# The square sums of a linear attention: each product streams 96 copies of a column of ones instead of one

## The chip, the cores and the metric

The kernel runs on the 8 cores of one Trainium2 chip. Every core works on its own two sequences of the batch of 16, and no core waits for another. The metric is the device time of the slowest core, in microseconds. In the profile PE is TensorE (PEld its weight loads), DVE VectorE, ACT ScalarE, POOL GpSimd and SP the engine that issues the transfers.

## The reference

Four blocks follow one another, each added to its input and normalized: a softmax attention, a gated feed-forward network, a linear attention with a recurrent state, and a second feed-forward network on 4-bit weights. The change is in the third block, and there in the norm of the queries and keys of each of 16 key heads:

```
def _l2norm(x):
    return x * lax.rsqrt(jnp.sum(x * x, axis=-1, keepdims=True) + 1e-06)
...
q = _l2norm(q) * scale
k = _l2norm(k)
...
def step(state, xs):
    state = state * jnp.exp(g_t)[..., None, None]
    kv_mem = jnp.einsum('bhvk,bhk->bhv', state, k_t)
    delta = (v_t - kv_mem) * beta_t[..., None]
    state = state + jnp.einsum('bhk,bhv->bhvk', k_t, delta)
    o_t = jnp.einsum('bhvk,bhk->bhv', state, q_t)
```

`x` has 128 features per head, and the sum runs over them.

## The kernel before, in words

`linear_attention` does the third block. It holds features on the 128 partitions and the 512 tokens of a core along the row, so the sum over the features of a token is a sum over partitions, and TensorE makes it. The block is a loop over the 16 key heads, written out head by head. Each engine has its own order of work, given by hand in a function `step(n)`, and the engines meet at semaphores. In step n four heads are under way: `ahead` prepares head n+1 (projection, convolution, norm, key matrices), `now` inverts a triangular matrix for head n in seven levels (`level_left`, `level_right`: many products of 64 columns in 16 bits), `solving` solves for head n-1 (products of 128 columns) and makes its gate (`gate`: products of 512 columns), `output` projects head n-2.

The square sums are one small link of `ahead`. POOL squares the convolved keys and queries into `qk_squares` (L1093). TensorE's `sums(m, which)` (L1680) then makes four products, one for each 128 tokens: the 128x128 block of squares is the weight, the column of ones `c["one"]` is what streams, and the result is a column of 128 sums in a column of the bank `PB[which]` of PSUM. Since the numbers are 32-bit floats, every such product is two passes in the trace, each with a weight load of its own: 8 passes for the keys, 8 for the queries, 256 for the kernel. ACT's `norm_of` (L1252) takes the four columns out of the bank and adds a small number, POOL raises them to the power -1/2 (L1101), and `rk_cast` spreads the result for the keys. In TensorE's `step`, the two calls stand around one level of the inversion:

```
solving(carried)
ahead(sums, 0)
now(level_right, 2)
ahead(sums, 1)
solving(first, 1)
now(level_left, 3)
solving(gate, 0)
```

The bank of the sums is the bank that held the projection of the same head; `sums` waits until the convolution has read it, and nobody else writes into it before `rk_cast`, which waits for `norm_of`.

Of the kernel before, what the change touches and what calls it, by code (L numbers as in the profile page):

```python
# [11 lines left out]
P = 128  # L12
# [8 lines left out]
ACT = mybir.ActivationFunctionType  # L21
# [5 lines left out]
class Norm:  # L27
# [5 lines left out]
    def __init__(self, ctx, nc, name, tiles, groups=1, strided=False):  # L33
        def sb(what, shape):
            return ctx.enter_context(nc.sbuf_tensor(f"{name}_{what}", shape, F32))

        self.tiles, self.groups, self.strided = tiles, groups, strided
        self.stats = sb("stats", [P, groups, tiles, 6])
        self.mv = sb("mean_var", [P, groups, tiles, 2])
        self.var = sb("var_eps", [P, groups, tiles])  # L40
        self.rstd = sb("rstd", [P, groups, tiles])

        names = "var_steps rstd_done xn_done xn_turned high_kept low_kept".split()
        self.s_step, self.s_rstd, self.s_xn, self.s_turned, self.s_high, self.s_low = (ctx.enter_context(nc.semaphore(f"{name}_{n}")) for n in names)
# [746 lines left out]
class Decays:  # L791
# [4 lines left out]

    def __init__(self, ctx, nc, c, XT, w_ab, ab_rows, bank, spare, nbeta, NT, scratch):
        self.nc, self.c, self.XT, self.bank, self.nbeta, self.NT = nc, c, XT, bank, nbeta, NT
        self.tmp = spare[:, 0, 0:4 * NT * 32].rearrange("p (k t h) -> p k t h", k=4, t=NT)
        self.cols = spare[:, 1, 0:NT * 32]  # L800
        self.turned = ctx.enter_context(nc.sbuf_tensor("decay_rows", [P, P], F32))
        self.w, self.row = w_ab, ab_rows
        self.scratch, self.s_scratch = scratch
        self.s = {k: ctx.enter_context(nc.semaphore("s_ab_" + k)) for k in ("projected", "scalar", "vector", "cast", "turned", "kept")}
        self.ab = bank[:, 0, 0:NT * 64].rearrange("p (t n) -> p t n", n=64)
        self.first = bank[:, 1:3, :].rearrange("p b (j t) -> p (b j) t", j=2)

    def sync_store(self, sp):

        sp.wait_ge(self.s["kept"], 1)  # L810
        for tt in range(self.NT):
            sp.dma_start(self.scratch[tt // 2, :, tt % 2, :], self.turned[tt * 32:tt * 32 + 32, :]).then_inc(self.s_scratch, 16)
# [76 lines left out]
def linear_attention(nc, c, X, XT, XH, XL, scratch, w_in, w_out, taps, first_loads, MP2, moves, NH, NP, next_weights):  # L889
# [9 lines left out]

    N = NH  # L900
    NT = 4 * NP
    with ExitStack() as ctx:
        def sb(name, shape, dt=F32):
            return ctx.enter_context(nc.sbuf_tensor(name, shape, dt))

        def sem(name):
            return ctx.enter_context(nc.semaphore(name))

        bank = ctx.enter_context(nc.psum_tensor("delta_banks", [P, 8, 512], F32))
# [9 lines left out]
        sq = sb("qk_squares", [P, 2, 512])  # L919
        norm = sb("qk_norm", [P, 8])  # L920
# [38 lines left out]
        s = {k: sem("s_" + k) for k in names}  # L959
# [3 lines left out]
        YB, XB, WB, PB = 0, (1, 2), 3, (4, 5, 6, 7)  # L963
# [16 lines left out]

        def keys_bank(m, b, part):
            return (YB, WB)[part] if m == 0 and b else PB[K + part]

        narrow = [slice(k * 64, k * 64 + 64) for k in range(4)]

# [214 lines left out]
        def _(act):  # L1200
            a = nc.scalar
# [47 lines left out]

            def norm_of(m, which):  # L1250
                act.wait_ge(s["ss_done"], m * 2 + which + 1)
                a.activation(norm[:, 4 * which:4 * which + 4], bank[:, PB[which], 0:4], ACT.Identity, bias=c["eps6"][:, 0:1]).then_inc(s["norm_done"], 1)  # L1252

            def keep_v(m, half):
                act.wait_ge(s["v_turned"], m * 2 + half + 1)
# [58 lines left out]
            def front():  # L1314
                decays.scalar_row(act)
                scale_out(0, K)
                decays.scalar_exp(act)
                decays.scalar_log(act)
                scale_out(0, Q)
                decays.scalar_decays(act)  # L1320
                a.preload_act_table(ACT.Silu)
                silu(0, K)
                scale_out(0, V0)
                silu(0, Q)
                decays.scalar_rows(act)
                norm_of(0, 0)
                scale_out(0, V1)
                norm_of(0, 1)
                kqv_high(1)
                silu(0, V0)  # L1330
                silu(0, V1)

            def step(n):
# [15 lines left out]
                now(keep_x, 2)  # L1349
                now(keep_t, 2)  # L1350
                ahead(norm_of, 0)
                ahead(norm_of, 1)
                solving(keep_first, 1)
# [42 lines left out]
        def _(dve):  # L1396
# [29 lines left out]
            def matrices(m, b):  # L1426

                dve.wait_ge(s["kk_done"], m * 2 + b + 1)
                if b == 0:
                    dve.wait_ge(s["scanned"], m * 4 + 4)  # L1430
                    if m >= 3:
                        dve.wait_ge(s["o_done"], (m - 2) * 2)
                for part in range(2):
                    v.tensor_tensor(MP2[:, m % 3, 2 * b:2 * b + 2, part, :], bank[:, keys_bank(m, b, part), 0:384].unsqueeze(1).to_broadcast([P, 2, 384]),  # L1434
                                    D[:, 2 * b:2 * b + 2, :], ALU.mult).then_inc(s["mp_done"], 1)
# [226 lines left out]
        def _(pe):  # L1662
            t = nc.tensor
# [16 lines left out]
            def sums(m, which):  # L1680

                pe.wait_ge(s["sq_done"], m * 2 + which + 1)
                pe.wait_ge(s["conv_done"], m * 4 + K + which + 1)
                for tt in range(4):
                    last = t.matmul(bank[:, PB[which], tt:tt + 1], sq[:, which, tt * P:tt * P + P], c["one"][:, 0:1], start=True, stop=True)
                last.then_inc(s["ss_done"], 1)

            def rk_cast(m):
# [17 lines left out]
            def keys(m, b):  # L1706
                if b == 0:
                    pe.wait_ge(s["k_unit"], m + 1)
                    pe.wait_ge(s["norm_done"], m * 2 + 2)
                    pe.wait_ge(s["silu_done"], m * 4 + Q + 1)  # L1710
                elif m:
                    pe.wait_ge(s["mp_done"], m * 4 + 2)
                else:
                    pe.wait_ge(decays.s["kept"], 1)
                o = b * 256
                for r, rhs in ((0, kn[:, :]), (1, cv[:, Q, :])):
                    to = keys_bank(m, b, r)
                    t.matmul(bank[:, to, 0:256], kn[:, o:o + P], rhs[:, o:o + 256], start=True, stop=True)
                    last = t.matmul(bank[:, to, 256:384], kn[:, o + P:o + 256], rhs[:, o + P:o + 256], start=True, stop=True)  # L1719
                last.then_inc(s["kk_done"], 1)  # L1720
# [91 lines left out]
            def front():  # L1812
                project(0, K)
                decays.tensor_project(pe)
                project(0, Q)
                decays.tensor_cast(pe)
                decays.tensor_turn(pe)
                project(0, V0)
                project(0, V1)
                for b in range(2):  # L1820
                    sums(0, b)
                rk_cast(0)
                for b in range(2):
                    keys(0, b)
# [56 lines left out]
            def step(n):  # L1881
# [14 lines left out]
                now(level_left, 2)  # L1896
# [6 lines that stand above are left out]
# [51 lines left out]
def program(nc, a, out, NB=16, NH=16):  # L1954
    NT = 2 * NB
    with ExitStack() as ctx:
# [41 lines left out]
        with ExitStack() as own:  # L1998

            matrices = own.enter_context(nc.sbuf_tensor("delta_matrices", [P, 3, 4, 2, 384], F32))  # L2000
            assert (NH - 1) % 3 == 0
            scales = matrices[:, 1:3, :, :, :].rearrange("p a k b t -> p (a k b t)").rearrange("p (m n) -> p m n", m=3)
            s_scales = own.enter_context(nc.semaphore("f1_scales_loaded"))

            s_first = own.enter_context(nc.semaphore("f1_gate_up_scales_loaded"))

            moves = [[(scales[16 * g:16 * g + 16, k, :], a[n][g:g + 1, :].to_broadcast([16, 2048]), s_scales if n == "sd" else s_first) for g in range(8)]
                     for k, n in enumerate(("sg", "su", "sd"))]
            linear_attention(nc, c, X, XT, XH, XL, scratch, a["w_in"], a["w_out"], a["taps"], (w_kqv, w_high, w_low, taps, w_ab, ab_rows), matrices, moves,
                             NH, NB // 2, (values[:, 0:2, :, :], scales, s_first, 16 * 16))  # L2010
            gated_ffn(nc, "f1", c, X, XT, XH, XL, values[:, 0:2, :, :], values[:, 2, :, :], (scales, s_scales, 16 * 8), [P] * 16, ACT.Gelu_apprx_tanh, None, None, None,
                      True, out, s_out, ready=(w_high, w_low))
# [71 lines left out]
```

## Time and profile before

| | |
|---|---|
| runs of the kernel before, slowest core | 777.73, 781.43, 785.8 us; median 781.43 us |
| profiled execution, its own time | 786.79 us |
| its span on the slowest core (core 1) | 785.1 us |
| spans of the eight cores | 768.9 to 785.1 us |
| mean granted clock of TensorE, core by core | 0.924 to 0.941 |
| busy on core 1: PE, PEld, DVE, ACT, POOL | 699.4, 599.3, 587.6, 437.4, 371.9 us |

The span is the time from the first to the last instruction of a core; the device time is a little longer. The granted clock is the share of TensorE's full clock that the chip let through: 1.00 in a row is 2.4 GHz, 0.50 is 1.2 GHz, and a row between the two covers stretches of both. PE counts as busy while a product is in flight, whether many columns stream or one.

### The profile page before, as it was taken

The numbers are of one execution on the slowest core, as the hardware profiler recorded it, in microseconds if no ns is written. First come the engines' busy times: TensorE is split into PE (matmuls) and PEld (weight loads), VectorE is DVE, ScalarE is ACT, GpSimd is POOL, SyncE is SP. The second block draws the span as 40 slices with busy tenths as digits, with TensorE's granted clock in tenths as the row PEclk, the third lists the DMA queues.
The fourth block names the chain that finished last, engine by engine and source line by source line (L and its number), as shares of the span: only waits on it lengthen the run. The fifth ranks groups of instructions, "written<-read, shape, count | busy, mean of one in ns | idle before, by whom it ended". The sixth has DMA issues, their size and how long they took to land. (4 is left out here: it accounts for less than half of the span.)

```text
span 785.1 us, 16041 instructions; the slowest of 8 cores (768.9 to 785.1 us)
## 1 busy us (share of the span) xinstructions
PE 699.4 (89%) x6185; PEld 599.3 (76%) x6185; DVE 587.6 (75%) x1097; ACT 437.4 (56%) x987; POOL 371.9 (47%) x365
## 2 busy tenths in 40 slices
PE   5999595588999999999999999999999988849996
PEld 4666384467888888888888888888888877737885
DVE  2654245877898989989899898998989874465554
ACT  1323352455666766766667666676765665424441
POOL 2322242543274564745747456474564543325540
PEclk9956797878999999999999999999999999968998
DMA  8700001112112031020210203203021014800000
GB/s 250 227 3 0 1 1 28 31 42 68 32 51 83 1 83 61 23 82 1 83 54 29 82 2 82 62 22 82 2 82 42 14 29 73 116 1 0 2 1 28
DMA packets 22987, 38.36 MB, mean 49 GB/s; under 512 B 4800, under 2 KB 11008, under 8 KB 22144
## 3 DMA queue, kind: packets, MB, share of 16 engines
q1 hardware_dynamic: 22912, 37.34, 18.1%
q8 instruction: 50, 0.82, 0.5%
q14 instruction: 25, 0.20, 0.1%
HBM read 36.74 MB, written 0.59 MB: 48 GB/s over the span
## 5 line engine op out<-in xcount | busy, mean ns | idle before, releaser
L1407 DVE SCALAR_TENSOR_TENSOR conv_out<-delta_banks,taps_head,conv_out 128x510 f32<-128x510 f32 (+2 forms) x192 | 139.5, 739 | 6.3 <-ACT conv_out L1211 4.3
L1524 DVE TENSOR_TENSOR y<-delta_banks,c_level 128x512 f16<-128x512 f32 x112 | 77.3, 690 | 27.4 <-PE delta_banks L1791 25.4
L1109 POOL TENSOR_TENSOR y_cols_low<-XT,y_cols_high 128x1024 fp32r<-128x1024 f32 x14 | 33.2, 2370 | 79.5 <-ACT y_cols_high L1235 79.5
L1434 DVE TENSOR_TENSOR delta_matrices<-delta_banks,decay 128x768 f32<-128x768 f32 x64 | 58.2, 953 | 16.5 <-PE delta_banks L1719 15.2
L1307 ACT ACTIVATE x<-delta_banks 128x512 f16<-128x512 f32 x80 | 47.6, 595 | 30.0 <-PE delta_banks L1809 29.9
L1677 PE MATMUL delta_banks<-XT_high,w_kqv_high 128*128 128x512 f32 x128 | 56.4, 440 | 6.0 <-PEq L520 3.5
L1211 ACT ACTIVATE conv_out<-delta_banks,taps_head 128x512 f32<-128x512 f32 x64 | 43.9, 685 | 27.9 <-PE delta_banks L1677 27.9
L1808 PEld LDWEIGHTS delta_banks<-y,t 128*128 128x128 f16 x640 | 45.0, 103 | 16.5 <-issue 9.7
L1808 PE MATMUL delta_banks<-y,t 128*128 128x64 f16 x640 | 52.1, 198 | 3.5 <-DVE y L1524 3.1
L1419 DVE TENSOR_TENSOR_SCAN decay<-decays_spread,decay_seeds 128x256 f32<-128x256 f32 x60 | 55.1, 918 | 0.0
L1312 ACT ACTIVATE t<-delta_banks 128x512 f16<-128x512 f32 x80 | 48.2, 602 | 11.1 <-PE delta_banks L1809 11.1
L1677 PE MATMUL delta_banks<-XT_high,w_kqv_low 128*128 128x512 f32 x128 | 51.8, 405 | 0.0
L1677 PE MATMUL delta_banks<-XT_low,w_kqv_high 128*128 128x512 f32 x128 | 51.7, 404 | 0.0
L1809 PE MATMUL delta_banks<-t,y 128*128 128x64 f16 x640 | 51.4, 198 | 0.0
L1248 ACT ACTIVATE conv_out<-conv_out 128x512 f32<-128x512 f32 x64 | 41.3, 645 | 16.0 <-DVE conv_out L1407 16.0
L1093 POOL TENSOR_TENSOR qk_squares<-conv_out 128x512 f32<-128x512 f32 x32 | 33.3, 1040 | 29.1 <-ACT conv_out L1248 29.1
L1150 POOL TENSOR_SCALAR_AFFINE_SELECT m<-delta_matrices 128x512 f16<-128x512 f32 x32 | 19.6, 637 | 57.0 <-DVE delta_matrices L1434 57.0
L1736 PE MATMUL delta_banks<-w_out_high,y_cols_high 128*128 128x256 f32 x128 | 38.7, 302 | 8.6 <-DVE y_cols_low L1491 4.5
L1828 PE MATMUL delta_banks<-w_solved,delta_matrices 128*128 128x128 f32 x256 | 36.5, 285 | 9.5 <-DVE w_solved L1546 9.5
L1809 PEld LDWEIGHTS delta_banks<-t,y 128*128 128x128 f16 x640 | 43.9, 101 | 0.2
L1101 POOL TENSOR_TENSOR qk_rnorm<-qk_norm,c_mhalf 128x4 f32<-128x4 f32 x32 | 33.6, 1052 | 20.1 <-ACT qk_norm L1252 20.1
L1828 PEld LDWEIGHTS delta_banks<-w_solved,delta_matrices 128*128 128x128 f32 x256 | 31.1, 191 | 13.0 <-DVE w_solved L1546 12.9
(249 smaller groups left out, 2247.3 us busy)
## 6 DMA issues: line engine op xcount, KB each, us to landing
w_kqv_head<-in_w_in SPq DMA_DIRECT2D x16, 512.0 KB, 7.2
decays_spread<-decay_scratch SPq DMA_DIRECT2D x15, 512.0 KB, 6.2
w_z_head<-in_w_in SPq DMA_DIRECT2D x16, 256.0 KB, 3.1
w_out_head<-in_w_out SPq DMA_DIRECT2D x16, 256.0 KB, 6.5
up_words<-in_pg SPq DMA_DIRECT2D x1, 1024.0 KB, 9.5
up_words<-in_pu SPq DMA_DIRECT2D x1, 1024.0 KB, 12.8
up_words<-in_pd SPq DMA_DIRECT2D x1, 1024.0 KB, 14.1
delta_matrices<-in_sg SPq DMA_DIRECT2D x8, 128.0 KB, 5.7
```

Of the source, the lines that this page charges most:

```text
L1211: a.activation(cv[:, ct, :], bank[:, PB[ct], :], ACT.Copy, scale=cw[:, m % 2, ct, 3:4]).then_inc(s["conv_scaled"], 1)
L1248: a.activation(cv[:, ct, :], cv[:, ct, :], ACT.Silu).then_inc(s["silu_done"], 1)
L1307: a.activation(halves(flat(X16), lv, 0), packed(bank[:, XB[0], :], lv), ACT.Copy).then_inc(s["x_kept"], 1)
L1312: a.activation(halves(flat(T16), lv, 1), packed(bank[:, XB[1], :], lv), ACT.Copy).then_inc(s["t_kept"], 1)
L1407: v.scalar_tensor_tensor(acc[:, :, lag:256], raw[:, :, 0:256 - lag], cw[:, m % 2, ct, 3 - lag:4 - lag], acc[:, :, lag:256], ALU.mult, ALU. ...
L1419: v.tensor_tensor_scan(D[:, k, 0:256], by[:, k, :], seed[:, k, 0:256], 0.0, ALU.mult, ALU.add)
L1434: v.tensor_tensor(MP2[:, m % 3, 2 * b:2 * b + 2, part, :], bank[:, keys_bank(m, b, part), 0:384].unsqueeze(1).to_broadcast([P, 2, 384]), D ...
L1524: v.tensor_tensor(Y16[:, lv, :, :].rearrange("p g (b two s) -> p g b two s", two=2, s=1 << lv)[:, :, :, 0, :], bank[:, YB, :].rearrange("p ...
L1677: ins = t.matmul(bank[:, PB[ct], :], a[:, kk, ct * P:ct * P + P], b[:, kk, :], start=kk == 0 and k == 0, stop=kk == 1 and k == 2)
L1808: t.matmul(packed(bank[:, XB[0], o:o + 64], lv), T16[:, g, blocks[k]], halves(Y, lv, 0), start=True, stop=True)
L1809: last = t.matmul(packed(bank[:, XB[1], o:o + 64], lv), Y, halves(T16[:, g, blocks[k]], lv, 1), start=True, stop=True)
L1828: last = t.matmul(bank[:, to, blocks[k]], lhs(k), rhs[:, blocks[k]], start=True, stop=True)
```

## The change

The column of ones is read 96 times side by side, so that a product streams 96 columns and writes 96 equal columns of sums. The four products of a call now fill 384 columns of the bank instead of 4, and ACT takes every 96th of them. The number of instructions on each engine, their order and their waits stay the same.

```diff
+    COPIES = 96
...
+        def sums_bank(which):
+
+            return bank[:, PB[which], 0:4 * COPIES].rearrange("p (t n) -> p t n", t=4)
...
-                a.activation(norm[:, 4 * which:4 * which + 4], bank[:, PB[which], 0:4], ACT.Identity, bias=c["eps6"][:, 0:1]).then_inc(s["norm_done"], 1)
+                a.activation(norm[:, 4 * which:4 * which + 4], sums_bank(which)[:, :, 0], ACT.Identity, bias=c["eps6"][:, 0:1]).then_inc(s["norm_done"], 1)
...
-                    last = t.matmul(bank[:, PB[which], tt:tt + 1], sq[:, which, tt * P:tt * P + P], c["one"][:, 0:1], start=True, stop=True)
+                    last = t.matmul(sums_bank(which)[:, tt, :], sq[:, which, tt * P:tt * P + P], c["one"][:, 0:1].to_broadcast([P, COPIES]), start=True, stop=True)
```

## Rows read from the trace of the kernel before

**Rows 1.** Cores: span and mean granted clock.

```profile
core 0: 768.9 us, clock 0.941
core 1: 785.1 us, clock 0.925
core 2: 778.6 us, clock 0.924
```

**Rows 2.** The page: granted clock in 40 equal slices, in tenths.

```profile
PEclk9956797878999999999999999999999999968998
```

**Rows 3.** Core 1, from sums to sums: stretch, length, busy by engine (instructions), clock, DMA.

```profile
227.12:260.64 33.52, 32.75 (x322) 28.85 (x321) 30.33 (x49) 22.40 (x54) 19.18 (x19) 0.95 0.18 48
260.64:292.74 32.10, 31.23 (x322) 27.77 (x321) 29.25 (x49) 22.41 (x54) 18.73 (x19) 1.00 0.20 51
292.74:324.81 32.07, 31.19 (x322) 27.75 (x321) 29.25 (x49) 22.40 (x54) 18.73 (x19) 1.00 0.14 50
324.81:356.94 32.13, 31.25 (x322) 27.77 (x321) 29.27 (x49) 22.40 (x54) 18.76 (x19) 1.00 0.19 51
356.94:390.44 33.50, 32.75 (x322) 28.83 (x321) 30.33 (x49) 22.40 (x54) 19.21 (x19) 0.95 0.17 48
390.44:423.74 33.30, 32.79 (x322) 29.00 (x321) 30.07 (x49) 22.40 (x54) 18.73 (x19) 0.95 0.16 49
...
455.81:489.38 33.57, 32.81 (x323) 28.91 (x322) 30.35 (x49) 22.41 (x55) 19.22 (x19) 0.95 0.18 49
...
585.65:619.14 33.49, 32.74 (x322) 28.82 (x321) 30.34 (x49) 22.11 (x54) 19.20 (x19) 0.95 0.12 33
```

**Rows 4.** The same twelve heads in one stretch, on cores 2 and 0.

```profile
213.50:607.99 394.49, 385.50 (x3842) 341.02 (x3841) 357.87 (x577) 268.54 (x637) 226.69 (x217) 0.97 0.30 48
213.79:604.64 390.85, 381.01 (x3842) 337.57 (x3841) 355.21 (x577) 268.58 (x637) 225.73 (x217) 0.98 0.18 49
```

**Rows 5.** Core 1: stretches around two falls of the clock, and an early one.

```profile
224.86:230.29 5.43, 5.34 (x67) 4.83 (x65) 5.40 (x11) 4.09 (x9) 4.08 (x5) 1.00 0.00 0
230.29:233.71 3.42, 3.42 (x20) 2.54 (x21) 3.38 (x5) 1.16 (x4) 3.34 (x2) 0.50 0.00 0
233.71:237.12 3.41, 3.41 (x36) 3.07 (x33) 3.04 (x6) 2.54 (x5) 0.98 (x2) 1.00 0.00 0
622.83:626.24 3.41, 3.41 (x25) 2.69 (x24) 2.90 (x5) 1.21 (x4) 0.58 (x1) 0.50 0.00 0
172.27:182.51 10.24, 7.68 (x76) 6.48 (x76) 8.58 (x15) 2.69 (x5) 2.43 (x2) 0.50 0.04 14
```

**Rows 6.** Core 1, in order of time: start, length, what, count [idle before].

```profile
226.12 0.97 PEld L1828 LDWEIGHTS delta_banks<-w_solved,delta_matrices 128*128 128x128 f32 x8
226.14 1.14 PE L1828 MATMUL delta_banks<-w_solved,delta_matrices 128*128 128x128 f32 x8
...
228.38 0.97 PEld L1685 LDWEIGHTS delta_banks<-c_one,qk_squares 128*128 128x128 f32 x8
228.41 1.03 PE L1685 MATMUL delta_banks<-c_one,qk_squares 128*128 128x1 f32 x8
...
229.30 0.64 PE L1828 MATMUL delta_banks<-v_less_rounded,t_last 128*128 128x128 f32 x4
...
230.02 0.42 ACT L1252 ACTIVATE qk_norm<-delta_banks,c_eps 128x4 f32<-128x4 f32 x2
```

**Rows 7.** Groups of PE by line and form: busy, mean ns, idle before.

```profile
L1685 PE MATMUL delta_banks<-c_one,qk_squares 128*128 128x1 f32 x256 | 31.8, 245 | 0.4 <-POOL qk_squares L1093 0.4
...
L1718 PE MATMUL delta_banks<-conv_out,k_unit 128*128 128x256 f32 x64 | 19.6, 388 | 0.0
...
L1719 PE MATMUL delta_banks<-conv_out,k_unit 128*128 128x128 f32 x64 | 12.5, 278 | 0.0
```

**Rows 8.** PE groups in 230.29:233.71 (clock 0.50), then in 294.81:300 (clock 1.00).

```profile
L1776 PE MATMUL delta_banks<-XT_low,w_z_high 128*128 128x512 f32 x2 | 1.3, 632 | 0.0
...
L1776 PE MATMUL delta_banks<-XT_low,w_z_high 128*128 128x512 f32 x3 | 1.2, 393 | 0.0
```

## The prediction, as it was put on record

> **What bounds the kernel now.** I read the cores first, then the clock along the span, then the head loop of the linear attention cut from sums to sums, and only then single instructions.
>
> The cores do the same work and differ by 16 us in span [rows 1]. The slowest, core 1, spends one stretch at half clock in the first block, which the third and fourth digit of the clock row show [rows 2]; the change doesn't touch that block. The head loop fills the middle of the span, nearly all at full clock. Cut from one head's sums to the next, it has two lengths and nothing between: about 32.1 us where the clock reads 1.00, about 33.5 us where it reads 0.95 [rows 3]. In a clean head PE is busy 31.2 of 32.1 us, DVE 29.25, ACT 22.4, POOL 18.7 [rows 3]: TensorE's own chain sets the pace, DVE is close behind, and TensorE's clock shows in the length at once.
>
> The 0.95 is one fall to half clock. On core 1 it reads 1.00 up to 230.29, 0.50 for 3.42 us, then 1.00 again [rows 5]. What the engine did before it: eight passes of the sums from 228.41, products of 128 columns at 229.30, a few small ones, and the fall [rows 6]. The engine did not pause: PE is busy 5.34 of the 5.43 us ahead of the fall [rows 5]. But a busy PE in a sum streams one column per weight load. Each fall of the loop that I looked at begins shortly after the end of a pair of sums: on core 1 in five of twelve heads, and a sixth after the last pair [rows 3, 5]. Other heads' sums are not followed by one. So the sums are the likely cause, but not a sufficient one; what decides between the heads the rows don't tell.
>
> What a fall costs: the gate's 512-column products run in it and take 632 ns instead of 393 [rows 8]. The mean of the five heads with a fall is 33.48 us, of the three clean ones shown 32.10, so **1.38 us** each [rows 3].
>
> **The change, part by part.**
>
> 1. *The added columns.* 256 passes get 95 more columns [rows 7]. In the group of sums the eight weight loads take 0.97 us and the next group starts 0.89 us after the first pass; eight passes with 128 columns, in the same number format, take the same 0.97 us of loads and end after 1.14 us instead of 1.03 [rows 6]. So a pass of 128 columns fits beside a weight load, and 96 fit better. Price on PE: **0**; from above 0.11 us for each of 32 calls, 3.5 us, if the tail of every group held up the next. From below there is no direct gain, as the loads remain.
>
> 2. *The later end of the sums.* The column sums reach PSUM at most 0.11 us later. ACT begins to take them at 230.02, 0.58 us after the end of the group at 229.44, because it is busy with other things [rows 6]. That covers the delay: 0. Should the cover be gone, POOL's power and the spreading of the key norm are late next, and the price would be those same 0.11 us a head, at most 1.8 us.
>
> 3. *ACT's read of every 96th column.* No row shows four values read with such a step. The bound from below is 0, from above a second 0.21 us for each call (the pair takes 0.42 [rows 6]), 6.7 us of ACT over 32 calls. ACT has about 9.7 us free in every head [rows 3], so I take 0 on the path.
>
> 4. *The clock.* This is the term that decides. With 96 columns the sums stream like the 128-column products beside them, which fill most of the head. Bound from below: the falls stay, 0. From above: all loop falls go. I take the upper end, because the loop has nothing else that streams so little for so long, and because heads without a fall show that the rest of the loop keeps the full clock by itself. On core 1 that is six falls x 1.38 = **8.3 us**. As a check with whole stretches: twelve clean heads are 385.2 us; core 2 takes 394.49, core 0 390.85 [rows 4], so they would gain 9.3 and 5.7 us. Every core gains, hence the slowest one too, whichever it is.
>
> 5. *The first heads.* The pipeline is not full there, and PE does pause: in the fall at 172.27 it is busy 7.68 of 10.24 us and DVE 8.58 [rows 5]. Filled sums may shorten this fall. Lower bound 0; upper bound, at the loop's rate of 1.38 us per 3.42 us of half clock, 4.1 us. I take 0, as DVE is the busier engine there and the pauses remain.
>
> Sum on the profiled execution: span 785.1 - 8.3 = 776.8, with the 1.7 us around the span (786.79 - 785.1) 778.5 us, or 0.9894 of it. The profiled execution lies 0.7% above the median of the runs, 781.43; 0.9894 of the median is **773 us**. Core 1's early stretch at half clock was perhaps not there in the fastest run, but the gain does not depend on it.
>
> By the Trainium skill, "TensorE: Matmul & The Clock Gate", section "Why this matters for your kernels", the clock drops mid-kernel when TensorE stands idle between bursts of products. By that rule the sums, in which PE does not stand idle, could not bring a fall, and filling them would give nothing. The rows speak against it here: PE is busy 98% of the time ahead of the fall.
>
> **The rivals.**
>
> - *The falls stay.* Busy-ness as the profile counts it is unchanged; if the clock follows that, or a pause elsewhere in the head, streamed columns do nothing. For it: seven of the twelve heads on core 1 have the same sums and no fall. Against it: the place of the falls just behind the sums, and the busy PE. Time: 781 us, chance 0.10. This is also the case in which the change doesn't do what it is made for.
> - *Half of them stay*, because the stretch around the sums still streams little on the small products of the inversion. Time: 781.4 - 4.1 = 777 us, chance 0.06. For it only that the falls follow the pair by a varying distance.
> - *Slower.* The columns are one address read 96 times. If such a read takes two steps per column, a pass is no longer hidden behind its load. A column costs (388 - 278) / 128 = 0.86 ns by the mean durations of 256 and 128 columns [rows 7], so 96 take 82 ns, beside about 111 ns from pass to pass (0.89 us by 8). Doubled, they take 165 ns: 54 ns more for each of 256 passes, 13.8 us on TensorE's chain. With the falls gone that is 781.4 - 8.3 + 13.8 = 787 us. It decides from 143 ns a pass on, where 256 x 32 ns eat the 8.3 us. Against it: nothing in the trace shows such a read as slow. Chance 0.04.
>
> **How the numbers follow.** The forecast, all or nearly all loop falls gone, has a chance of 0.80, and the predicted time is its own: 773 us. The measurement can tell about 1% from no change. The forecast is itself 1.06% of gain, from 5.7 us (about four falls, core 0) to 9.3 us (about seven, core 2), plus up to 4.1 us of the first heads and less up to 3.5 us of hidden columns: I give 0.51 to over 1% and 0.29 to under it. To the second go the falls that stay (0.10), half of them (0.06) and half of the slower case (0.02). Over 1% slower gets the other half and something unforeseen: 0.04. Faster therefore 0.51, the same 0.45, slower 0.04.
>
> The range: its low end is 781.4 - 9.3 - 4.1 = 768, and 2 us lower since the runs shown spread by 0.5% to either side; the high end is the case in which the falls stay, 781.4 us. From 766 to 782 us.
>
> **What would show each step.** Right: every head of the loop at 1.00 and about 32.1 us on all cores; no stretch of 0.50 between the third head and the end of the loop; the gate at about 393 ns everywhere; eight passes of sums in at most 1.14 us, with the next group starting 0.9 us after the first. Step 3 shows in the duration of ACT's `norm_of`, step 5 in the stretch of the first three heads. Wrong would be heads of 33.5 us that remain, falls that move to another place of the head, clean heads longer than 32.1 us (the columns on the path), or a new bound of DVE that keeps a head at 32.1 us or more for another reason. A slowest core that is held up by a stretch at half clock outside the loop would blur the sum without touching the mechanism.

## The result, and the profile after

| | before | after |
|---|---|---|
| runs, slowest core | 775.5, 777.73, 781.43, 785.8 us | 767.33, 767.84, 768.51, 768.83 us |
| median | 779.58 us | 768.17 us |
| profiled execution, its span | 786.79, 785.1 us | 768.51, 766.8 us |
| falls to half clock in the head loop, 8 cores, 104 heads | 43 | 0 |

The ratio is 0.9866, with a 95% interval from 0.9833 to 0.9898: 11.4 us between the medians. Forecast were 773 us, in a range from 766 to 782. A "fall" is a stretch at 0.50 that begins between the sums of the fourth head and 6 us behind the last sums; the heads counted are the thirteen from the fourth on, on each core. All 43 falls of before begin 3.05 to 3.74 us after the first pass of a head's sums. Where a ratio below leaves out runs of a kernel (826.64 us of the kernel before; 781.31 and 843.52 us of the changed one), cores of one die had run them at a lower clock than the other die.

The cores after, span and mean granted clock (before: [rows 1]):

```profile
core 0: 762.5 us, clock 0.954
core 1: 763.2 us, clock 0.954
core 2: 765.1 us, clock 0.954
core 3: 766.8 us, clock 0.952
```

They differ by 4 us instead of 16. The clock row of the page, which answers to [rows 2], has nines from the tenth slice to the thirty-fifth:

```profile
PEclk9998886789999999999999999999999999959998
```

The next view answers to [rows 3, 4]. It shows core 3, the slowest, from sums to sums: stretch, length, busy time of PE, PEld, DVE, ACT and POOL with instructions, clock, DMA. Two heads of the loop come first, then all twelve together, the rest of the span, and the first three heads.

```profile
215.49:247.57 32.08, 31.27 (x323) 27.80 (x321) 29.24 (x49) 22.41 (x55) 18.75 (x19) 1.00 0.33 51
247.57:279.66 32.09, 31.27 (x322) 27.78 (x321) 29.27 (x49) 22.39 (x54) 18.75 (x19) 1.00 0.29 51
...
215.49:600.57 385.08, 375.30 (x3842) 333.65 (x3841) 350.94 (x577) 268.58 (x637) 224.85 (x217) 1.00 0.30 49
600.57:766.80 166.23, 137.12 (x1018) 121.05 (x1016) 95.22 (x178) 72.94 (x174) 62.96 (x60) 0.91 0.19 29
131.22:215.49 84.27, 66.75 (x633) 56.27 (x632) 68.05 (x109) 47.19 (x100) 38.86 (x41) 0.90 0.30 52
```

Every head has the length of a clean head of before, at 1.00. Twelve of them take 385.08 us; before, core 2 took 394.49 and core 0 390.85 [rows 4]. The number of instructions is the same as there, 3842 on PE.

The line of the sums, now L1690, and ACT's read of them, L1257, over the whole span: operation, count, shortest/median/longest ns, first and last start, form.

```profile
L1690 PEld LDWEIGHTS delta_banks<-c_one,qk_squares x256: 186/192/192, 131.0 to 602.7; 128*128 128x128 f32 x128
L1690 PE MATMUL delta_banks<-c_one,qk_squares x256: 243/275/350, 131.2 to 602.8; 128*128 128x96 f32 x128
...
L1257 ACT ACTIVATE qk_norm<-delta_banks,c_eps x32: 263/266/275, 132.3 to 603.6; 128x4 f32<-128x4 f32 x32
```

The same place as in [rows 6], one head of core 3 in order of time:

```profile
248.88 0.97 PEld L1690 LDWEIGHTS delta_banks<-c_one,qk_squares 128*128 128x128 f32 x8
248.91 1.11 PE L1690 MATMUL delta_banks<-c_one,qk_squares 128*128 128x96 f32 x8
...
249.80 0.64 PE L1833 MATMUL delta_banks<-v_less_rounded,t_last 128*128 128x128 f32 x4
...
250.47 0.42 ACT L1257 ACTIVATE qk_norm<-delta_banks,c_eps 128x4 f32<-128x4 f32 x2
```

The loads take 0.97 us as before, the group ends 0.08 us later, and the next group starts 0.89 us after the first pass, as before. ACT's pair takes the same 0.42 us.

### The profile page after: what moved, and what is told of

Read it like the earlier page. It is cut to its first block and busy times, and to the rows that moved or that the text cites. A ratio compares the mean times of both kernels' runs of the same rounds, so it can differ in the third digit from the quotient of the medians.

```text
span 766.8 us, 16041 instructions; the slowest of 8 cores (762.5 to 766.8 us)
## 1 busy us (share of the span) xinstructions
PE 679.9 (89%) x6185; PEld 586.9 (77%) x6185; DVE 583.5 (76%) x1097; ACT 437.5 (57%) x987; POOL 370.4 (48%) x365
## 5 line engine op out<-in xcount | busy, mean ns | idle before, releaser
L1813 PEld LDWEIGHTS delta_banks<-y,t 128*128 128x128 f16 x640 | 42.4, 99 | 15.9 <-issue 8.3
L1813 PE MATMUL delta_banks<-y,t 128*128 128x64 f16 x640 | 49.7, 194 | 4.4 <-DVE y L1529 4.0
L1814 PE MATMUL delta_banks<-t,y 128*128 128x64 f16 x640 | 49.2, 194 | 0.0
L1814 PEld LDWEIGHTS delta_banks<-t,y 128*128 128x128 f16 x640 | 41.6, 98 | 0.2
```

Source lines behind the costliest of these rows:

```text
L1813: t.matmul(packed(bank[:, XB[0], o:o + 64], lv), T16[:, g, blocks[k]], halves(Y, lv, 0), start=True, stop=True)
L1814: last = t.matmul(packed(bank[:, XB[1], o:o + 64], lv), Y, halves(T16[:, g, blocks[k]], lv, 1), start=True, stop=True)
```

## The experiments

Theory A in the expectations is the prediction's own: what TensorE streams around the sums sets the clock behind them.

### Fewer copies: how much filling does it take?

```diff
-    COPIES = 96
+    COPIES = 8
```

> 8 copies instead of 96. Theory A (the clock falls because the pair of sums streams few columns, and more columns at this place hold it by degrees): falls remain in the loop, fewer than the 4 to 7 a core of the kernel before, about 2 to 4 of twelve heads; 771 to 777 us. Rival B (any width over one column is enough, for instance because a product of one column is a form of its own): no fall in the loop, 767 to 769 us. Rival C (the fall count is luck of the run and the columns do nothing): 4 to 7 falls, 775 to 786 us.

Measured: 771.73 us, ratio 0.9904 (0.9869 to 0.9939); 8 falls in 104 heads, spread as 0, 2, 0, 1, 1, 2, 0 and 2 over the cores. These are fewer than the 2 to 4 a core that I expected from theory A; rivals B and C, with no falls and with as many as before, are out. Two heads of core 7, the columns as above:

```profile
218.10:251.60 33.50, 32.75 (x323) 28.83 (x322) 30.30 (x49) 22.39 (x55) 19.16 (x19) 0.95 0.20 48
251.60:283.70 32.10, 31.22 (x323) 27.76 (x322) 29.25 (x49) 22.42 (x55) 18.73 (x19) 1.00 0.21 51
```

Where a fall remains it costs what it cost before, 1.40 us. Seven more columns in each of a head's 16 passes take away 35 of 43 falls. So, from one profile of each, the share of the heads with a fall goes down by degrees with the columns streamed; eight copies are neither too few to matter nor enough.

```diff
-    COPIES = 96
+    COPIES = 24
```

> 24 copies instead of 96. Theory A: no or hardly any fall in the loop, clean heads of 32.1 us, 767 to 770 us; the gain does not need passes that stream as long as their weight load lasts. Rival D (the passes have to stream for most of the time of their load, as 96 columns do): falls remain in a third of the heads or more, 772 to 780 us.

Measured: 770.94 us, ratio 0.9894 (0.9834 to 0.9954), 0 falls, so rival D is out. The loop takes 385.0 to 385.6 us on all cores, as with 96; the longest, on core 2:

```profile
213.31:598.87 385.56, 374.99 (x3842) 333.21 (x3841) 351.19 (x577) 268.80 (x637) 225.12 (x217) 1.00 0.27 49
```

The four runs lie at 766.78, 767.68, 774.21 and 774.66 us; in the profiled one, the last, two of the cores had a lower clock in the last block, with all heads clean. This belongs to another part of the kernel (last section).

The keys' sums alone, with 96 columns for the keys and one for the queries:

```diff
-                    last = t.matmul(sums_bank(which)[:, tt, :], sq[:, which, tt * P:tt * P + P], c["one"][:, 0:1].to_broadcast([P, COPIES]), start=True, stop=True)
+                    to, n = sums_bank(which)[:, tt, :], COPIES if which == 0 else 1
+                    last = t.matmul(to[:, 0:n], sq[:, which, tt * P:tt * P + P], c["one"][:, 0:1].to_broadcast([P, n]), start=True, stop=True)
```

> 96 copies for the sums of the keys, one for those of the queries. Theory A: the two calls with the small products between them are one thin stretch of about 2 us; filling half of it is enough: no or hardly any fall in the loop, 767 to 770 us. Rival E (each call is thin enough by itself): falls remain behind the sums of the queries in about as many heads as before, 774 to 782 us.

Measured: 771.14 us, ratio 0.9898 (0.9841 to 0.9954), 0 falls, loop 384.9 to 385.3 us; again two cores had a lower clock in the last block of the profiled execution. One filled call of the two is enough, and rival E is out: the queries' eight passes of one column bring no fall by themselves. The loop on core 0:

```profile
213.27:598.46 385.19, 375.26 (x3843) 333.63 (x3842) 351.14 (x577) 268.82 (x637) 225.10 (x217) 1.00 0.26 49
```

### The same columns in another place of the head

The sums have one column again, and eight products of 96 columns whose results nobody reads (16 passes, as many as the sums have) stand in front of the head's first key matrices:

```diff
-                    last = t.matmul(sums_bank(which)[:, tt, :], sq[:, which, tt * P:tt * P + P], c["one"][:, 0:1].to_broadcast([P, COPIES]), start=True, stop=True)
+                    last = t.matmul(sums_bank(which)[:, tt, 0:1], sq[:, which, tt * P:tt * P + P], c["one"][:, 0:1], start=True, stop=True)
...
+                if b == 0:
+                    for tt in range(8):
+                        t.matmul(bank[:, PB[Q], 384:384 + COPIES], kn[:, tt % 4 * P:tt % 4 * P + P], c["one"][:, 0:1].to_broadcast([P, COPIES]), start=True, stop=True)
```

> The sums stream one column again; eight added products of 96 columns a head (16 passes), whose results are read by nobody, stand ahead of the first key matrices. Theory A: the falls behind the sums stay, 4 to 7 of twelve heads a core, with 1.3 to 1.5 us each; every head is longer by 16 passes x 0.111 us = 1.8 us, in all 800 to 815 us. Rival F (what counts is how many columns a head streams in all): no falls in the loop, all heads alike at 33.9 us, about 797 us.

Measured: 802.55 us in its one run, 42 falls in 104 heads. A head without and one with a fall, core 1, the same columns:

```profile
219.56:253.00 33.44, 32.68 (x339) 29.50 (x337) 29.26 (x49) 22.53 (x55) 18.72 (x19) 1.00 0.29 49
321.09:355.89 34.80, 34.16 (x338) 30.53 (x337) 30.34 (x49) 22.54 (x54) 19.20 (x19) 0.95 0.22 47
```

As many falls as before, each begun 3.04 to 3.74 us after the first pass of a head's sums (before: 3.05 to 3.74). So it matters where the columns stream, not how many a head has, and rival F is out. In the head of core 1 that starts at 219.56 the added passes come 12 us behind the sums:

```profile
231.67 2.00 PE L1723 MATMUL delta_banks<-c_one,k_unit 128*128 128x96 f32 x16
233.51 0.41 PE L1726 MATMUL delta_banks<-k_unit 128*128 128x256 f32 x1
```

They give a second answer. They hold TensorE for 1.84 us (231.67 to 233.51), yet a clean head grew by 1.3 us, from 32.1 to 33.44, and not by the 1.8 that I expected. TensorE had some 0.5 us to give away at this place of a clean head.

### Half the passes

In the 32-bit format each product is two passes. With squares and ones written in the rounded 32-bit format that other tiles of the kernel use already, it is one, here with 128 copies (the line in which POOL writes the rounded one is left out):

```diff
-    COPIES = 96
+    COPIES = 128
...
+        sqr = sb("qk_squares_r", [P, 2, 512], F32R)
+        one_r = sb("one_r", [P, 1], F32R)
...
-                g.tensor_tensor(sq[:, which, :], cv[:, K + which, :], cv[:, K + which, :], ALU.mult).then_inc(s["sq_done"], 1)
+                g.tensor_tensor(sqr[:, which, :], cv[:, K + which, :], cv[:, K + which, :], ALU.mult).then_inc(s["sq_done"], 1)
...
-                    last = t.matmul(sums_bank(which)[:, tt, :], sq[:, which, tt * P:tt * P + P], c["one"][:, 0:1].to_broadcast([P, COPIES]), start=True, stop=True)
+                    last = t.matmul(sums_bank(which)[:, tt, :], sqr[:, which, tt * P:tt * P + P], one_r[:, 0:1].to_broadcast([P, COPIES]), start=True, stop=True)
```

> The squares and the ones are written in the rounded 32-bit format, so that a product is one pass instead of two, with 128 copies: 8 passes and 8 weight loads a head fewer. Theory G (TensorE's own chain sets the length of a head): heads of 32.1 - 8 x 0.111 = 31.2 us, 16 x 0.9 = 14 us less, 753 to 757 us, if no falls come back; a thin stretch half as long should not bring them back. Rival H (DVE's order or a wait between engines holds the head): heads stay within 0.3 us of 32.1, 763 to 768 us.

Measured: 767.76 us, ratio 0.9851 (0.9822 to 0.988), 0 falls. The changed kernel itself, run beside it on the same chip, gave 768.12 us, ratio 0.9848 (0.9819 to 0.9877), 0 falls:

> The changed kernel once more, for its own spread beside the next three. Theory A: no fall in the loop on any core; 767 to 769 us in most runs. What the runs of the kernels with 24 copies and with the keys alone suggest besides: now and then two cores stay at half clock through the whole last block, which makes a run 772 to 775 us; if that belongs to the fewer columns, it will not be seen here, if it is luck, it will in some run.

A head of the rounded version, core 3:

```profile
213.78:245.88 32.10, 30.57 (x315) 26.97 (x314) 29.24 (x49) 22.42 (x54) 18.71 (x19) 1.00 0.32 51
```

PE has 0.7 us less to do and the head is as long as before. The waits show where it went. PE's waits for others between 250 and 500 us on core 3: the rounded version, then the changed kernel (line waited at, releaser, us in total, times, longest).

```profile
PE delta_banks L1836 <- DVE w_solved L1554: 5.3, 8, 0.7
PE delta_banks L1836 <- ACT v_less_rounded L1298: 4.1, 7, 0.6
PE delta_banks L1784 <- DVE conv_out L1415: 1.1, 7, 0.2
```

```profile
PE delta_banks L1833 <- DVE w_solved L1551: 5.3, 8, 0.7
```

The second and third waits are new: 5.2 us in seven heads, the 0.7 us that were saved in each. TensorE reached the next group earlier and stood there until ACT and DVE had its operands. DVE's longest waits in the same stretch, here in the rounded version, come to 8.4 and 7.7 us in the changed kernel too:

```profile
DVE y L1532 <- PE delta_banks L1799: 8.4, 8, 1.1
DVE delta_matrices L1442 <- PE delta_banks L1727: 7.7, 8, 1.0
```

So theory G is out and rival H holds: the sums don't lie on the path that sets a clean head.

The same half of the passes, now thin: the edit just shown, with 2 copies instead of 128. Against the changed kernel the line of the copies becomes:

```diff
-    COPIES = 96
+    COPIES = 2
```

> Squares and ones in the rounded format, one pass a product as in the run with 128 copies, but only 2 columns in each: the thin stretch of a call is four passes (about 0.45 us) instead of eight (0.9 us), and nothing fills it. Theory A (the stretch in which TensorE streams hardly any columns makes the falls, by degrees): the shorter stretch makes fewer falls, between the 43 of 104 heads of the kernel before and the 8 of 8 copies: 5 to 20; heads without a fall 32.1 us, with one 33.5 us. Theory J (a fall needs the thin products at all, however short the stretch): falls in about 40 of 104 heads. Theory K (the rounded format, not the filled columns, ended the falls in the run with 128 copies): 0 falls. Device time about 768 us with no falls, 770 to 775 us with 5 to 20, about 779 us with 40.

Measured: 781.45 us in its one run, beside 780.72 us of the kernel before; 46 falls in 104 heads. Theory K is out: the format alone ends no fall. Theory J had the number right, yet its rule, however short the stretch, fails in the run with the keys alone filled: eight thin passes a head were left there, as many as here, and no head fell. At first sight the run also speaks against theory A, since the thin passes take half as long. The order of time on core 3 says otherwise:

```profile
247.80 0.58 PE L1693 MATMUL delta_banks<-one_r,qk_squares_r 128*128 128x2 f32 x4
...
248.74 0.58 PE L1693 MATMUL delta_banks<-one_r,qk_squares_r 128*128 128x2 f32 x4
249.99 0.66 PE L1836 MATMUL delta_banks<-v_less_rounded,t_last 128*128 128x128 f32 x4 [0.67 <-ACT v_less_rounded L1298]
```

From the start of the pair to the next 128-column group it is 2.19 us here and 2.18 us before (227.12, where the first stretch of [rows 3] begins, to 229.30 in [rows 6]). ACT's operand pins the far end, so the passes that were saved became 0.67 us in which PE stood. In those 2.2 us the sums stream as little as before, and the clock falls as often. My expectation of 5 to 20 falls was wrong: I took the passes for the length of the stretch. The reading that the pause did here what the saved passes did before fits, but rests on this run alone. The pause by itself brings no fall: the 128 copies have one like it (0.6 us, in the waits above) and no fall.

### Filling the idle stretches of the drain

Behind the last head the block drains, and there TensorE does stand idle. 37 products of 512 columns whose results nobody reads, into banks that are free there, were put where it waits:

```diff
                 y_turn_last(0)
+                filler(WB, 17)
                 out_product_last(0)
                 y_turn_last(1)
+                filler(WB, 11)
                 out_product_last(1)
                 for u in range(2):
                     after.tensor(nc, pe, X, after_banks[u], c["ident"], u, True)
+                    if u == 0:
+                        filler(YB, 9, yH)
```

> The changed kernel, and in the drain of the linear attention 37 products of 512 columns whose result nobody reads, put where TensorE waits (17, 11 and 9 ahead of the three last waits). Theory I (the drain's half clock, 20 us long, costs time because products and the first ones of the last block run in it): no stretch of 0.50 from about 668 to 690, the last out products 0.12 us apart instead of 0.21, 3 to 5 us less, 763 to 766 us. Rival J (the drain waits for DVE, ACT and POOL, and the clock there costs nothing, or the added products come late and hold up the chain): 767 us or more.

Measured: 764.28 us, ratio 0.9836 (0.9769 to 0.9903), against 768.12 of the changed kernel on the same chip; three of its four runs lie within 0.7 us of each other, one at 774.72, in which two cores of one die took 772 and 773 us (last section). In the profile the part behind the last sums takes 163.1 to 163.5 us instead of 166.1 to 166.8; on core 2:

```profile
599.29:762.60 163.31, 142.06 (x1055) 124.60 (x1053) 95.20 (x178) 72.95 (x174) 63.03 (x60) 0.96 0.17 30
```

In the changed kernel TensorE waits in it as follows (core 3, in order of time):

```profile
673.60 0.55 PE L1741 MATMUL delta_banks<-w_out_high,y_cols_high 128*128 128x256 f32 x1 [4.45 <-DVE y_cols_low L1496]
...
680.27 0.55 PE L1741 MATMUL delta_banks<-w_out_high,y_cols_high 128*128 128x256 f32 x1 [2.92 <-issue]
```

Five-microsecond stretches of that place in the changed kernel (core 3), then with the filling (core 2):

```profile
670.00:675.00 5.00, 1.40 (x6) 1.43 (x7) 4.07 (x6) 1.15 (x2) 2.95 (x3) 0.78 0.00 0
675.00:680.00 5.00, 2.35 (x12) 1.95 (x10) 2.52 (x5) 1.15 (x2) 0.00 (x0) 0.50 0.00 0
680.00:685.00 5.00, 3.75 (x16) 3.38 (x16) 3.52 (x12) 0.60 (x1) 1.06 (x1) 0.50 0.00 0
```

```profile
670.00:675.00 5.00, 4.39 (x27) 3.68 (x27) 3.25 (x5) 0.76 (x2) 1.75 (x2) 1.00 0.00 0
675.00:680.00 5.00, 4.36 (x26) 3.47 (x25) 4.34 (x12) 1.15 (x2) 1.07 (x1) 1.00 0.01 3
680.00:685.00 5.00, 3.09 (x15) 2.15 (x13) 3.41 (x10) 1.20 (x2) 0.70 (x1) 1.00 0.00 0
```

The whole stretch at half clock of the changed kernel (core 3), then what is left of it with the filling (core 2):

```profile
672.80:693.30 20.50, 12.67 (x46) 10.68 (x47) 11.22 (x25) 4.28 (x8) 5.58 (x8) 0.50 0.00 0
```

```profile
685.00:688.40 3.40, 3.12 (x7) 2.49 (x8) 1.71 (x2) 1.02 (x3) 2.75 (x4) 0.51 0.00 0
```

20.5 us at half clock on core 3, and 17.1 to 20.5 on the others, became 3.4 on every core. Here it was idle TensorE that lowered the clock, and products of 512 columns in the pauses kept it up. Theory I holds, but for the 3.4 us that it did not expect; rival J is out. With the rounded sums as well:

> Both of the former together. By G and I: their gains add, 749 to 754 us. By H and J: 763 us or more.

Measured: 765.11 us, ratio 0.9812 (0.9787 to 0.9837). Heads 32.1 us, the part behind the last sums 163.1 to 163.5: the drain's gain (theory I) and nothing more from the rounded sums (rival H). By their medians both versions beat the changed kernel by 3 to 4 us, on the same chip. But for the 774.72, their runs lie at 763.64 to 765.41 us; those of the changed kernel and of the rounded sums without the filling at 767.14 to 768.36.

## Why the prediction was right, point by point

**Step 1, the added columns: 0.** Right. A pass of 96 columns stays behind its weight load; the next group starts after the same 0.89 us. The rival of a read that takes two steps per column is out: at the 54 ns a pass of the prediction the next group would have started 0.4 us later. The median pass takes 275 ns, where the other 32-bit products of 128 columns took 278 [rows 7].

**Step 2, the later end of the sums: 0.** Right. The group ends at 250.02, ACT takes the sums at 250.47. The cover is 0.45 us instead of 0.58.

**Step 3, ACT's stepped read: 0.** Right: 266 ns in the median, and the pair takes the 0.42 us of before.

**Step 4, the clock: 1.38 us for each fall, all of them gone.** Right in the mechanism and in the price. The 43 falls are gone in both profiles of the changed kernel and in those with 24 copies, 96 for the keys alone and 128 rounded ones. The eight-copy run shows the falls by degrees, the run with columns elsewhere that place matters, the rounded 2-copy run that halving the passes alone doesn't help. The rivals in which all or half of the falls stay are out. What decides between heads with the same sums, which the prediction left open, stays open.

By the Trainium skill, "TensorE: Matmul & The Clock Gate", section "Why this matters for your kernels", a pause between bursts of products is what lowers the clock. In the loop the trace does not agree: PE was busy 5.34 of the 5.43 us ahead of a fall [rows 5], and at least 98% of such a stretch ahead of each of the 43. In the drain it agrees: with the pauses of 4.45 and 2.92 us filled, 17 of 20.5 us at half clock were gone.

**Step 5, the first heads: 0.** Right in the time: 84.2 to 84.4 us from the first sums to the fourth on the cores after, 84.1 to 84.6 before. The half clock did get shorter there, from between 20.5 and 23.9 us in all to 17.1 on every core, and the time did not follow (0.1 us in the mean). So the 1.38 us of a fall are a price of the loop; by that rate 3.4 to 6.8 us less at half clock would have given 1.4 to 2.8 us. The stretch on core 3 before, to be set beside 131.22:215.49 above:

```profile
128.84:213.29 84.45, 69.95 (x633) 58.92 (x632) 68.83 (x110) 47.18 (x100) 38.86 (x41) 0.86 0.32 52
```

**The size was off: 11.4 us between medians for 8.3.** The term counted one core's falls by 1.38 us. Part of the difference is the metric. The slowest core is the one that had most falls, or another loss beside them. In the profile of before, leaving core 1 with its early loss aside, core 2 is the slowest. From its 778.6 us to the 766.8 of core 3 after are 11.8 us: 9.4 in the loop (394.49 to 385.08), 4.4 behind the last sums, and 2.0 lost as core 3 came to its fourth sums later (215.49 against 213.50). The 4.4 us were not in the sum, which took what follows the loop as given, and the seventh fall of core 2 was not either. The part of core 2 behind its last sums, and the stretch at half clock in it:

```profile
607.99:778.60 170.61, 142.03 (x1018) 125.48 (x1016) 95.25 (x178) 73.04 (x174) 62.97 (x60) 0.87 0.16 29
632.64:646.30 13.66, 11.66 (x82) 10.09 (x83) 3.99 (x10) 4.16 (x8) 4.58 (x5) 0.51 0.01 1
```

The stretch as long after the last sums runs after the change as follows (core 3); 142 products of PE fall in it instead of 82:

```profile
625.22:638.88 13.66, 11.09 (x142) 9.90 (x143) 6.20 (x14) 7.27 (x14) 5.86 (x6) 1.00 0.01 2
```

Such a stretch, 25 to 27 us after a core's last sums, occurs in the profiles with falls in the loop, on some of their cores, and in none without. The part behind the last sums takes 164.3 to 170.6 us on the cores before and 166.1 to 166.8 after, in the mean 167.0 and 166.3: the 4.4 us come from one core whose part was long in that execution. Why the two go together stays open; no run tested it. With the falls the change took away a spread between cores, and the slowest of eight gains more from that than the mean core (774.0 to 764.3 us of span, 9.7 us, of which some 1.7 are core 1's early loss, which the change doesn't touch).

**One sentence was wrong without harming the sum: "TensorE's own chain sets the pace".** Eight passes fewer in a head gave nothing, and 1.84 us more cost 1.3. The waits suggest a path that goes through DVE (29.25 of 32.1 us busy, with its waits for key matrices and inversion products), with the sums beside it and TensorE next to it, with some 0.5 us of room. A fall adds 1.5 us to PE's busy time in a head (32.75 instead of 31.23 [rows 3]), more than that room, which would be why it shows in the length; no run isolates this. The price held because it was read from whole heads with and without a fall, not from PE's share of busy time.

## What to carry to other kernels

- A busy TensorE is not a streaming one: look for groups of products with a few columns per weight load, and for falls of the granted clock just behind them. Streaming more copies was free here up to the 128 columns tried, since a pass stayed behind its weight load.
- Take the price of a clock fall from whole stretches with and without one, and only for that part of the kernel: in the first heads less half clock gave nothing. Where the metric is the slowest of several cores, count the worst core, and its later stages too.
- Passes that are saved in front of a wait become idle time, and here the clock fell as often (46 falls against 43). Look for what pins the far end before a stretch is called shorter.

## What was not expected

In the profiled executions with 24 copies and with filled keys alone, two neighbouring cores of one die ran most of the last block at a granted clock of 0.81, between the two levels seen elsewhere, and took 772 to 773 us. The run with 24 copies, core 2, then core 0 in the same block:

```profile
696.00:769.00 73.00, 68.65 (x356) 61.25 (x354) 36.01 (x68) 27.58 (x53) 24.27 (x24) 0.81 0.00 1
```

```profile
696.00:765.50 69.50, 61.28 (x357) 53.76 (x355) 37.19 (x71) 26.35 (x53) 24.46 (x24) 0.96 0.02 8
```

My expectation for the repeated run called this half clock; the profiles show 0.81. With 96 columns two cores of a die fell behind as well, in the 774.72 us of the drain version (cores 2 and 3, mean clock 0.933, where the other runs have 0.960 to 0.965); no profile of that run was kept, so that it is the same is not shown. Whether filled sums make such losses more frequent was not tested. Core 1 before had another loss to the clock, 34.13 us at 0.50 in the first block with PE busy all the time:

```profile
39.15:73.28 34.13, 34.13 (x205) 22.62 (x204) 15.44 (x58) 9.81 (x15) 8.08 (x10) 0.50 0.01 2
```

Neither stands in the third block, where the sums are, and neither cause was looked into. The Trainium skill, "TensorE: Matmul & The Clock Gate", section "Seeing it yourself", knows a limit that takes a whole die to 13/16 of the clock, 0.81, soon after a third core of the die starts dense products. The level agrees with the trace; that it takes the whole die does not, since cores 0 and 1 of that die kept 0.96. Whether it is this limit, no run here shows.
